# A graph attention layer on one core: the first node groups prepared during the edge stages, a root by Sqrt and a Newton step, four record buffers

### What is the reference?

```python
x = [50000, 256]; src, dst, edge_type_2, edge_weight = [12500], dst sorted   # H = 8 heads of C = 32
h = jnp.maximum(_layernorm(x), 0.0)
loop = jnp.arange(n)                              # one self loop for every node, type 0, weight 1
src, dst = concat([src, loop]), concat([dst, loop])
x_src, x_dst = (h @ W_src.T).reshape(n, H, C), (h @ W_dst.T).reshape(n, H, C)
xs_j, xd_i = x_src[src], x_dst[dst]
alpha = jnp.sum(xs_j * att_src[etype], axis=-1) + jnp.sum(xd_i * att_dst[etype], axis=-1)
alpha = jnp.where(alpha >= 0, alpha, 0.2 * alpha)
m = jax.ops.segment_max(alpha, dst, num_segments=n)
a = jnp.exp(alpha - m[dst])
a = a / segment_sum(a, dst)[dst] * ew[:, None]
out = segment_sum(xs_j * a[:, :, None], dst).reshape(n, H * C) + bias
h = _layernorm(out + h, ln1_g, ln1_b)
ff = jax.nn.gelu(h @ ffn_W1.T + ffn_b1, approximate=False) @ ffn_W2.T + ffn_b2
return x + _layernorm(h + ff, ln2_g, ln2_b)
```

### Which lines change?

- Over the pairs the root moves from GpSimd's `pow` to ScalarE's Sqrt, followed on VectorE by a reciprocal and a Newton step (`front_root`, `front_rstd`). GpSimd only gathers there.
- ScalarE copies the scores and the base of both chunks at once; TensorE's and VectorE's waits on `xs_out` follow. The masks are cut in four portions, the scores in seven.
- The inputs of the first four node groups are loaded as the last pairs leave their buffers. The statistics of groups 0 and 1 are taken at the last two pairs, their roots by GpSimd before scatters 16 and 24, their ReLU by ScalarE before the Exp, their turns in sum pairs 1 and 8. Group 1's lift is left to the first step of the node pipeline.
- Records have four buffers (in place of two), in the space of `cand` and the scans. The fix rows come from two queues.
- The backward scan of the sums takes a running maximum of the forward sums, without the product by `at_end`.

```diff
 RB = 4
 SB = 4
+RO = 4
 SPLITS = 9
 NB = 4
-FRONT_AT = 16
+TURN_AT = (1, 8)
+RSTD_AT = (16, 24)
...
+        records_at = used[0]
         cand, scan_a, scan_b = (part([HEADS, P]) for _ in range(3))
         prob = part([2 * HEADS, P])
+        rec_out = arena[:, records_at:records_at + 2 * RO * D].rearrange("p (a b) -> p a b", a=2 * RO)
+        assert 2 * RO * D <= 2 * HEADS * P
+        fix_a, fix_b, fix_rec = (prob[:, 2 * n:2 * n + 2, :].rearrange("p h e -> p (h e)") for n in range(3))
         edge_p, own_p = prob[:, 0:HEADS, :], prob[:, HEADS:2 * HEADS, :]
         distance, eq = part([4, P]), part([4, P])
         msg_in = part([2 * SB, D])
-        rec_out = part([4, D])
-        fix_a, fix_b, fix_rec = (a.rearrange("p h e -> p (h e)")[:, 0:D] for a in (cand, scan_a, scan_b))
...
-            for i in range(2):
-                eng.wait_ge(agg_stored[i], 16 * ((NPAIR + 1 - i) // 2))
+            for i in range(RO):
+                eng.wait_ge(agg_stored[i], 16 * ((NPAIR + RO - 1 - i) // RO))
+
+        def sums_rows(p, c):
+
+            return sums[0:EP].rearrange("(j p c) d -> p c j d", p=P, c=2)[p, c]
+
+        def node_buf(g):
+
+            return (g.off + NPAIR) % NB
...
+        def front_slots(q):
+
+            return min(2, NPAIR - 2 * q), slice(2 * (q % 2), 2 * (q % 2) + min(2, NPAIR - 2 * q))
+
+        def front_root(eng, q):
+
+            pairs, at = front_slots(q)
+            eng.wait_ge(x_prepared, 2 * (2 * q + pairs))
+            eng.activation(root[:, at, :], vareps[:, at, :], ACT.Sqrt).then_inc(x_root, 1)
+
         def front_rstd(eng, q):
 
-            pairs = min(2, NPAIR - 2 * q)
-            at = slice(2 * (q % 2), 2 * (q % 2) + pairs)
-            eng.wait_ge(x_prepared, 2 * (2 * q + pairs))
+            pairs, at = front_slots(q)
+            eng.wait_ge(x_root, q + 1)
             wait_count(eng, h_ready, TG * (2 * q - 2))
-            eng.tensor_tensor(rstd[:, at, :], vareps[:, at, :], minus_half[:, 0:pairs * TG].rearrange("p (a t) -> p a t", t=TG),
-                              ALU.pow).then_inc(x_pow, 1)
-            eng.wait_ge(x_pow, q + 1)
+            eng.reciprocal(root[:, at, :], root[:, at, :]).then_inc(x_pow, 1)
+            eng.wait_ge(x_pow, 3 * q + 1)
+            eng.scalar_tensor_tensor(out=rstd[:, at, :], in0=root[:, at, :], scalar=-0.5, in1=root[:, at, :],
+                                     op0=ALU.mult, op1=ALU.mult).then_inc(x_pow, 1)
+            eng.wait_ge(x_pow, 3 * q + 2)
+            eng.tensor_tensor(vareps[:, at, :], vareps[:, at, :], rstd[:, at, :], ALU.mult).then_inc(x_pow, 1)
+            eng.wait_ge(x_pow, 3 * q + 3)
+            eng.scalar_tensor_tensor(out=rstd[:, at, :], in0=vareps[:, at, :], scalar=1.5, in1=root[:, at, :],
+                                     op0=ALU.add, op1=ALU.mult).then_inc(x_rstd, 1)
+            eng.wait_ge(x_rstd, q + 1)
             eng.tensor_tensor(shift[:, at, :], minus_mean[:, at, :], rstd[:, at, :], ALU.mult).then_inc(x_scaled, 1)
...
-                wait_count(eng, xs_out, TG * (f.n - 1) + t + 1)
+                wait_count(eng, xs_out, 2 * (f.n - 1) + 1)
                 to = ps_x[:, t, 0:c1]
             else:
                 wait_count(eng, msg_made, 2 * (f.n - 2) + t - 1)
+                wait_count(eng, xs_out, 2 * (f.n - 1))
...
+            def load_nodes(g):
+                b = node_buf(g)
+                if g.n < NB:
+                    sp.wait_ge(h_ready, TG * (NPAIR - NB + g.n + 1))
+                wait_count(sp, nh_ready, TG * (g.n - NB + 1))
+                sp.sem_inc(sp_gate, 1)
+                wait_count(sp, x_res_ready, g.n - NB + 1)
+                sp.dma_start(xb[:, b, :, :], x_tiles[:, bass.ds(TG * g.n, TG), :]).then_inc(x_in[b], 16)
+
             def pair(j):
 
                 if not j.exists(NPAIR):
...
                 sp.wait_ge(msg_made, 2 * j.n + 2)
                 sp.dma_start(msgs.rearrange("(j p c) d -> j p c d", p=P, c=2)[j.n],
                              msg_out[:, j.par, :, :]).then_inc(msg_stored[j.par], 16)
+                g = j.n - (NPAIR - NB - 2)
+                if 0 <= g < NB:
+                    load_nodes(Step(0, g, 4))
             steps(sp, pair, 0, NPAIR, *PAIR_LOOP)
...
-                                 rec_out[:, 2 * j.par:2 * j.par + 2, :]).then_inc(agg_stored[j.par], 16)
+                                 rec_out[:, 2 * (j.off % RO):2 * (j.off % RO) + 2, :]).then_inc(agg_stored[j.off % RO], 16)
...
-            at_row = lambda p: sums[0:EP].rearrange("(j p c) d -> j c p d", p=P, c=2)[:, :, p, :]
             for c in range(2):
-                for to, p in ((fix_a, 0), (fix_b, P - 1)):
-                    sp.dma_start(to[c:NCH:2, :], at_row(p)[:, c]).then_inc(fix_in, 16)
+                sp.dma_start(fix_a[c:NCH:2, :], sums_rows(0, c)).then_inc(fix_in, 16)
             steps(sp, nodes, 0, NG + 1, *NODE_LOOP)
...
+                if c.n in RSTD_AT:
+                    input_rstd(Step(0, RSTD_AT.index(c.n), 4))
                 b = c.off % RB
                 wait_count(pool, rows_stored[b], 16 * c.before(RB))
                 pool.sem_inc(pool_gate, 1)
                 pool.indirect_dma_start(row_of[b], bass.IndirectOffsetOnAxis(ap=records[:, c.n, 0:1], axis=0),
                                         records[:, c.n, 1:2], None).then_inc(rows_stored[b], 16)
 
+            def input_rstd(g):
+                pool.wait_ge(n_prepared, 2 * g.n + 2)
+                wait_count(pool, nh_ready, TG * (g.n - 1))
+                pool.tensor_tensor(n_rstd[:, g.par, :], n_var[:, :], minus_half[:, 0:TG], ALU.pow).then_inc(n_pow, 1)
+                pool.wait_ge(n_pow, g.n + 1)
+                pool.tensor_tensor(n_shift[:, g.par, :], n_mm[:, :], n_rstd[:, g.par, :], ALU.mult).then_inc(n_scaled, 1)
+
             def pair(j):
                 gather(j)
-                if j.n >= 2 and j.n % 2 == 0:
-                    front_rstd(pool, j.n // 2 - 1)
             pool.wait_ge(in_order, 1)
-            steps(pool, pair, 0, NPAIR + 2, *PAIR_LOOP)
+            steps(pool, pair, 0, NPAIR, *PAIR_LOOP)
...
                     first_rstd(n)
+                if n.exists(NG) and n.n > 0:
                     input_residual(n)
                 if o.exists(NG):
                     second_rstd(o)
...
-            for g in range(2):
-                input_rstd(Step(0, g, 4))
+            pool.wait_ge(rec_made, 1)
+            input_residual(Step(0, 0, 4))
...
-                        act.wait_ge(xs_done, TG * j.n + t + 1)
-                        if t < 2:
-                            wait_count(act, msg_made, 2 * (j.n - 2) + t + 1)
-                            act.copy(base[:, 2 * j.par + t, :], ps_x[:, t, 0:D])
-                            act.copy(dst_sc[:, 2 * j.n + t:2 * j.n + t + 1, :], ps_x[:, t, D:WV].rearrange("p (o s) -> p o s", o=1)).then_inc(xs_out, 1)
-                        else:
-                            act.copy(src_sc[:, 2 * j.n + t - 2:2 * j.n + t - 1, :], src[:, t - 2, D:D + SC].rearrange("p (o s) -> p o s", o=1)).then_inc(xs_out, 1)
+                        if t == 1:
+                            act.wait_ge(xs_done, TG * j.n + 2)
+                            wait_count(act, msg_made, 2 * (j.n - 1))
+                            act.copy(base[:, 2 * j.par:2 * j.par + 2, :], ps_x[:, :, 0:D])
+                            act.copy(dst_sc[:, 2 * j.n:2 * j.n + 2, :], ps_x[:, :, D:WV]).then_inc(xs_out, 1)
+                        if t == 3:
+                            act.wait_ge(xs_done, TG * j.n + TG)
+                            act.copy(src_sc[:, 2 * j.n:2 * j.n + 2, :], src[:, :, D:D + SC]).then_inc(xs_out, 1)
                     if t == 1 and (j + 1).exists(NPAIR):
                         front_hi(act, j + 1)
+                    if t == 1 and j.n % 2 == 0 and (j + 2).exists(NPAIR):
+                        front_root(act, j.n // 2 + 1)
                 if (j + 2).exists(NPAIR):
                     front_relu(act, j + 2)
...
+            def input_relu(a):
+                act.wait_ge(n_scaled, a.n + 1)
+                wait_count(act, nt_turned, KC * (a.n - 1))
+                for t in range(TG):
+                    act.activation(h[:, a.par, t, :], xb[:, node_buf(a), t, :], ACT.Relu,
+                                   bias=n_shift[:, a.par, t:t + 1], scale=n_rstd[:, a.par, t:t + 1]).then_inc(nh_ready, 1)
+
             act.wait_ge(alpha_turned, 1)
             act.copy(cand[0:NCH], ps_t[0:NCH, :, :].rearrange("p k (q e) -> p (k q) e", q=4)).then_inc(alpha_copied, 1)
+            for g in range(2):
+                input_relu(Step(0, g, 4))
             act.wait_ge(diff_ready, 2)
             act.activation(prob[0:NCH], prob[0:NCH], ACT.Exp).then_inc(exp_ready, 1)
...
-                if j.n == FRONT_AT + 1:
-                    input_relu(Step(0, 0, 4))
-                if j.n == FRONT_AT + 2:
-                    input_hi(Step(0, 0, 4))
+                if j.n - 1 in TURN_AT:
+                    input_hi(Step(0, TURN_AT.index(j.n - 1), 4))
```

(113 more changed lines are left out.)

### Where does the old version spend its time?

How to read it: one execution, slowest core, us unless ns; L and a number is a source line. 1 busy time by engine, 2 the same in 40 slices (tenths; PEclk the granted TensorE clock), 3 DMA queues, 4 the chain that set the end, 5 groups by cost and what they waited for, 6 DMA issues and landing times.

```text
span 3291.9 us, 56992 instructions
## 1 busy us (share of the span) xinstructions
PE 3006.8 (91%) x19965; PEld 2742.5 (83%) x19965; DVE 2233.6 (68%) x6179; ACT 1809.6 (55%) x3492; POOL 1769.4 (54%) x1543
## 2 busy tenths in 40 slices
PE   4777326699999999999999999999999999999998
PEld 4676314699999999899999999999999999999997
DVE  6766615467777777777777777777777777777775
ACT  4666214455555555555555555555555555555554
POOL 5777560555555555555555555555555555555552
PEclk9999657799999999999999999999999999999999
DMA  4443436222222222222222122112222222122210
GB/s 146 130 135 119 90 78 194 45 59 60 60 62 59 60 61 60 54 62 59 59 60 58 59 59 58 59 59 58 59 58 59 58 59 59 58 59 58 59 46 26
DMA packets 86991, 228.73 MB, mean 69 GB/s; under 512 B 19367, under 2 KB 23501, under 8 KB 86706
## 3 DMA queue, kind: packets, MB, share of 16 engines
q1 hardware_dynamic: 53922, 145.96, 12.9%
q0 software_dynamic: 31664, 78.07, 11.1%
q10 hardware_dynamic: 1120, 1.05, 0.1%
HBM read 146.85 MB, written 78.20 MB: 68 GB/s over the span
## 4 chain that ended last, share of the span: by engine, by line
PE 79%; DVE 1%; POOL 1%; ACT 1%; issue 1%; DMA 0%; DVEq 0%; POOLq 0%; ACTq 0%
PE ps_f L1274 32%; PE ps_a L1289 11%; PE ps_a L1291 11%; PE ps_a L1290 11%; PE ps_x L1311 8%; PE ps_t L1321 3%; PE ps_t L1299 2%; ACT h L705 0%; DVE act_lo L1139 0%; DVE arena L1065 0%; POOL arena L575 0%; ACT ps_f L699 0%; POOL n_rstd L592 0%; DMA arena<-sums,node_rows 0%; DVE arena L1105 0%
## 5 line engine op out<-in xcount | busy, mean ns | idle before, releaser
L1139 DVE TENSOR_TENSOR act_lo<-ps_f,act_hi 128x512 fp32r<-128x512 f32 x784 | 540.0, 689 | 742.2 <-ACT ps_f L699 741.9
L698 ACT ACTIVATE act_hi<-ps_f,hidden_bias 128x512 fp32r<-128x512 f32 x784 | 537.1, 685 | 865.4 <-PE ps_f L1274 865.4
L1289 PE MATMUL ps_a<-ffn_hi,act_hi 128*128 128x256 f32 x3136 | 901.5, 287 | 2.9 <-DVE arena L1105 2.6
L1291 PE MATMUL ps_a<-ffn_hi,act_lo 128*128 128x256 f32 x3136 | 888.6, 283 | 0.0
L1290 PE MATMUL ps_a<-ffn_lo,act_hi 128*128 128x256 f32 x3136 | 884.9, 282 | 0.0
L1274 PE MATMUL ps_f<-zt_hi,ffn_hi 128*128 128x512 f32 x1568 | 617.9, 394 | 5.8 <-DVE act_lo L1139 5.6
L1289 PEld LDWEIGHTS ps_a<-ffn_hi,act_hi 128*128 128x128 f32 x3136 | 592.0, 189 | 31.9 <-issue 4.8
L1274 PE MATMUL ps_f<-zt_lo,ffn_hi 128*128 128x512 f32 x1568 | 617.0, 394 | 0.0
L1274 PE MATMUL ps_f<-zt_hi,ffn_lo 128*128 128x512 f32 x1568 | 616.7, 393 | 0.0
L1290 PEld LDWEIGHTS ps_a<-ffn_lo,act_hi 128*128 128x128 f32 x3136 | 591.5, 189 | 24.0
L1291 PEld LDWEIGHTS ps_a<-ffn_hi,act_lo 128*128 128x128 f32 x3136 | 591.3, 189 | 0.0
(11 more groups left out here) (226 smaller groups left out, 5449.5 us busy)
## 6 DMA issues: line engine op xcount, KB each, us to landing
xb<-in_x SPq DMA_DIRECT2D x98, 512.0 KB, 5.8
out<-arena SPq DMA_DIRECT2D x98, 512.0 KB, 5.1
msgs<-arena SPq DMA_DIRECT2D x49, 256.0 KB, 2.0
arena<-msgs SPq DMA_DIRECT2D x49, 256.0 KB, 4.3
sums<-arena SPq DMA_DIRECT2D x49, 256.0 KB, 3.2
arena<-sums,node_rows POOLq DMA_INDIRECT x392, 3.7
xb<-in_x,arena POOLq DMA_INDIRECT x196
arena<-in_w_t SPq DMA_DIRECT2D x2, 1024.0 KB, 8.0
```

The source lines that it names most:

```text
L698: act.activation(act_hi[:, m % AB, :], ps_f[:, m % 2, :], ACT.Gelu, bias=hidden_bias[:, m:m + 1]).then_inc(act_hi_ready, 1)
L1139: dve.tensor_tensor(act_lo[:, m % AB, :], ps_f[:, m % 2, :], act_hi[:, m % AB, :].bitcast(F32), ALU.subtract).then_inc(act_lo_ready, 1)
L1289: pe.matmul(to, act_hi[:, m % AB, cols], ffn2[0][:, m, :], start=(m == 0 and t % 2 == 0), stop=False, skip_group_check=True)
L1291: ins = pe.matmul(to, act_lo[:, m % AB, cols], ffn2[0][:, m, :], start=False, stop=(m == MF - 1), skip_group_check=True)
```

### How long did it take before?

| | before |
|---|---|
| time, median of 3 | 3291.51 us (3289.65 to 3294.86) |
| profiled execution: time, span | 3293.65 us, 3291.9 us |
| TensorE busy | 3006.8 us (91%) |
| VectorE busy | 2233.6 us (68%) |
| ScalarE busy | 1809.6 us (55%) |
| GpSimd busy | 1769.4 us (54%) |

### What was expected?

GpSimd was taken to pace the pairs, and its late root for group 0 to stop the sums. Terms 45 + 54 + 6 + 7 = 112 us gave 3180 us, range 3153 to 3208.

### What happened to the run time?

The kernel now needs 2.2% less time.

| | before | after |
|---|---|---|
| time, median of 8 | 3291.14 us (3287.36 to 3294.86) | 3219.53 us (3215.22 to 3222.30) |
| ratio to before | | 0.9783 (0.9772 to 0.9794) |
| span of the profiled execution | 3291.9 us | 3221.3 us |

A forecast was written before the change was run, and what follows sets the result against it.

The forecast's parts named there:

- The stand of the sums is worth 54 us, record buffers and sharing with the scatters 6 us.: Sums, 441 to 495 us: roots between scatters remove 54 us; four record buffers and shared DMA engines together 6 us.
- Without `pow` GpSimd is no longer the pace of the pairs, and a pair takes 5.2 us in place of 6.1: 45 us.: Pairs: TensorE and hand-overs set about 5.2 us in place of GpSimd's 6.1; 0.9 us on 49 pairs, 45 us.
- a wait of ScalarE for scatter 24: End of pairs: this or slower scatters holding the sums as long as now, plus costly Sqrt/ReLU changes, gives 3300 us.
- Shorter scans, smaller last scores, a second queue for the fix rows, one residual less: 7 us.: Shorter scan chain, smaller last scores, second queue for fix rows and one residual less on GpSimd: 7 us together.
- The time ends slower if ScalarE pays for each change between Sqrt and ReLU.: Pairs: each change adds more than the 0.9 us a pair won; with sums held as now, 3300 us; slower chance 0.03.

### Why the direction was right and the size was not

The kernel took 71.6 us less. The main cause is that the sums no longer stand still. Before, after 18 of 49 pairs they stood for 54 us, waiting for node group 0's root, which GpSimd computed only after its last scatter. Moving that one root between the scatters, in the kernel before and with nothing else changed, made the kernel 45 us faster (ratio 0.9863, 0.9846 to 0.9879).

- "The stand of the sums is worth 54 us, record buffers and sharing with the scatters 6 us." Together 60 us, and the sums got shorter by 65.7 us, from 180.6 to 114.9 us. That the total is so close is in part luck. With the root alone moved in the kernel before, the sums took 139.5 us: 41.1 us of the 54, since pairs that had run alone at 2.37 us then took 2.85 us on the mean, most of them beside scatters. Four record buffers in place of two gave 8.6 us in the traces and 7 us in the kernel's time. The 16.0 us between (139.5 to 123.5, both with two record buffers) belong to no term of the forecast, and no run separates them. Leaving out the last 58 scatters, 57 of which run beside the sums, gave 16 us more. The forecast named this sharing and gave it no size of its own.
- "Without `pow` GpSimd is no longer the pace of the pairs, and a pair takes 5.2 us in place of 6.1: 45 us." This is the step that failed, twice. First, the new pace was too quick: it was TensorE's busy mean and a margin for hand-overs, without the work that comes only now and then. The last ReLU came 18.6 us sooner, not 45. An undisturbed couple of pairs takes 10.66 us, 5.33 a pair, but the mean from pair 6 to pair 48 is 5.62 us (236.1 / 42), against 6.03 us (253.1 / 42) before. The disturbances add 12.2 us over these 42 pairs. VectorE, busy 119.55 of 140 us, now carries the Newton step. With a portion of the scores (171.4 to 173.3 us) before that step, the next ReLU starts 7.4 us after the last in place of 5.8, and GpSimd waits for it. TensorE waited 1.75 us for VectorE there, and its granted clock then read 0.56 from 177.7 to 182.0 us, after 1.00; its 128x272 matmuls came 0.23 us apart in place of 0.13, the lower of its two levels (1.2 and 2.4 GHz). With that the next couple took 12.76 us.
- Second, the forecast carried the pairs' gain straight to the end. It named a wait of ScalarE for scatter 24, but only as a reason for a slower kernel, and put all waits on GpSimd at the end of the pairs at nothing in its sum. Of the 18.6 us, 16.1 were gone before the last score was done. VectorE waited 5.68 us for a message store, beside which the early node loads and the scatters now ran, and 12.58 us at the last pair for the root before scatter 16, because variance and mean of the two groups shared one slot. Before, it had waited 2.2 us at the last two pairs; the difference matches the 16.1 us. A second slot alone was not the cure: with it the kernel took as long as without (0.9782 against 0.9783), since the Exp then waited behind group 1's ReLU for the root before scatter 24. With both roots brought forward to scatters 10 and 14 as well, the kernel took 4 us (by the ratios) to 6.3 us (by the medians) less than with two slots alone.
- That does not make the quicker pairs worthless. With `pow` put back on GpSimd the changed kernel took 21 us longer (0.9847), because the scatters, and all that waits for the roots between them, start with the last gather, and that then came 22.4 us later. In the traces the work put at the end of the pairs cost about what the quicker pairs won.
- "Shorter scans, smaller last scores, a second queue for the fix rows, one residual less: 7 us." From the last score to the sums 1.3 us were won (44.7 to 43.4), from the last record to the groups' steady start nothing (44.5 both), and behind that 1.2 us.
- "The time ends slower if ScalarE pays for each change between Sqrt and ReLU." It does not: between 30 and 340 us the timeline of the changed kernel shows no table load, and a root takes 0.22 us. The Trainium skill, page "ScalarE: Activation LUTs", section "Table sets: the hidden batching unit", says that cheap functions such as ReLU and copy are in every set; the trace agrees. What Sqrt did add is two table loads, at 19.57 us before the first root and at 358.75 us before the Exp; the kernel before has neither. Each takes 1.28 us, the 1283 ns that the Trainium skill gives (same page, section "What ACT_TABLE_LOAD costs"), and both fell in time in which ScalarE waited for VectorE.

What stays open: the other wait at the end of the pairs, 5.68 us for the message store, was not tried alone, so that the early node loads or the scatters delay this store is argued and not shown. With both roots at scatters 10 and 14 the sums began 13.2 us sooner and ended only 4.7 us sooner. An estimate at 0.35 us a scatter, the mean from the run without the last 58, gives the seven more scatters beside them 2.5 of these 8.5 us. VectorE's wait for message loads grew by as much as the sums did (33.9 to 42.3 us), but why is not explained. Of the 16.0 us of the sums that no run separates, the 15 fewer scatters beside them (55 in place of 70) would be 5 us by the same estimate; the masks in four portions and the input work at pairs 1 and 8 were not put back alone.

### What carries over to other kernels?

Time won on the pacing engine is forecast from two things: the ring of hand-overs, in which each engine waits for the one before it, and the fullest engine with its occasional extra work. The busy mean alone does not give it. It is then followed to the next place where engines meet, before it is added to the sum. When work is slipped between the instructions of a queue that waits for transfers, every slot, buffer and in-order neighbour behind it inherits those waits; and taking one such wait away shows nothing while a second ends later. A stand that is removed gave less than its length here (41 of 54 us), since what had followed it alone now shared the DMA engines.

### What did the runs show of the hardware?

Indirect scatters of 128 elements of 4 bytes cost the transfers beside them far more than their bytes: 57 of them are 29 KB, beside 25.7 MB of messages and records. With 57 of them beside the sums, the DMA engines moved 219 GB/s at a busy share of 0.81; without them 262 GB/s at 0.79. Without them a 256 KB load landed in 3.4 in place of 4.9 us, though the scatters come from GpSimd's queue and the loads from SyncE's. The Trainium skill, page "Trainium Kernel Development and Optimization", section "Key Constraints", says that transfers of all queues run on the same 16 DMA engines and interleave; the runs agree. The Trainium skill, page "DMA: Bandwidth & Descriptors", section "Specifications", asks for at least 512 B a transfer for full rate; no run here varied the size.
